# One column of each attention turn fetched row by row by SyncE, and one zero fill per pair of table groups

### Which function is being tuned?

```python
xs = (x @ Ws).reshape(n, H, C)                 # n = 12500, H = 2, C = 32
al_s = jnp.einsum('nhc,hc->nh', xs, a_s)
al_d = jnp.einsum('nhc,hc->nh', xd, a_d)
e = leaky_relu(al_s[src] + al_d[dst], 0.2)     # per edge
m = segment_max(e, dst); ex = jnp.exp(e - m[dst])
alpha = ex / segment_sum(ex, dst)[dst]
out = segment_sum(xs[src] * alpha[:, :, None], dst) + b
```

### What was edited?

In the attention layers, column 24 of slot 0 is no longer gathered by GpSimd in turns 1 to 24. During turn `it` SyncE reads the 128 ids of that column for turn `it + 1` into registers, 16 at a time (32 ids behind each of the stores of slots 0 to 3), and issues one DMA per id for one row of `table`. When all have landed, at the end of the turn, it raises `rows_here`, for which VectorE now waits in addition at slot 0. The ids are laid out beforehand, by one DMA at the start, into `row_ids`. The load of `alpha_raw` for the next turn moves behind slot 0's store. At the start, one zero fill instead of two goes ahead of the first pair and behind each pair's table writes; the remaining 17 instead of 9 follow the table.

```diff
+LATE = (ITER - PAIRS - 2) // 2
+BY_ROW = (0,)
+RG = 16
+ROW_GROUPS = (2, 2, 2, 2, 0)
+PASS_STEPS = ONE_STEP + (ITER - 1) * (J - 1) * 16
...
+            with nc.allow_non_contiguous_dma(reason="ids of whole columns, one per partition, laid in rows"):
+                for n, b in enumerate(BY_ROW):
+                    sp.dma_start(row_ids.rearrange("(i n) p -> n p i", n=len(BY_ROW))[n],
+                                 src.rearrange("(p i b j) -> b j p i", i=ITER, b=SLOTS, j=J)[b, J - 1]).then_inc(ids_turned, 16)
...
-            for n in range(EARLY):
-                zero_fill(n, n % 2)
+            zero_fill(0, 0)
...
-                        for n in range(PER_PAIR):
-                            zero_fill(it * PER_PAIR + EARLY + n, n % 2)
+                        zero_fill(it + 1, 0)
...
+            def fetch_rows(it, g):
+
+                n = g // (P // RG)
+                first = g % (P // RG) * RG
+                _, picked = nc.values_load_multi_w_load_instructions(
+                    row_ids[bass.ds(len(BY_ROW) * (it + 1) + n, 1), first:first + RG], engines=(mybir.EngineType.SP,),
+                    min_val=0, max_val=N - 1, skip_runtime_bounds_check_because="ids of nodes lie in 0..N-1")
+                for i, node in enumerate(picked):
+                    sp.dma_start(slot_rows[first + i:first + i + 1, BY_ROW[n], J - 1, :],
+                                 table[bass.ds(node, 1), :]).then_inc(rows_landed[n], 16)
+
+            def rows_are_here(n):
+                sp.wait_ge(rows_landed[n], 16 * P)
+                sp.sem_clear(rows_landed[n])
+                sp.sem_inc(rows_here[n], 1)
+
+            def fetch_step(L, it, b):
+
+                done = sum(ROW_GROUPS[:b])
+                for g in range(done, done + ROW_GROUPS[b]):
+                    if g % (P // RG) == 0:
+                        held(slot_ready, (L + 1) * CHUNKS + (it + 1) * SLOTS + BY_ROW[g // (P // RG)] + 1)
+                    fetch_rows(it, g)
...
+                def turn(it, fetching):
                     for b in range(SLOTS):
                         K = (L + 1) * CHUNKS + it * SLOTS + b
                         store_sums(K, it * JI + b * J, 0)
 
                         sums_are_stored(0, K + 1 - CHUNKS // 2)
-
+                        if fetching and b == 0:
+                            load_alphas(it + 1)
+                        if fetching:
+                            fetch_step(L, it, b)
+                    if fetching:
+                        rows_are_here(0)
...
-                    for j in range(J):
+                    for j in range(J - (b in by_row)):
                         gather(slot_rows[:, b, j, :], table, ring_ids[:, b * J + j:b * J + j + 1])\
                             .then_inc(gathered[b], 16)
...
-                with pool.Fori(0, ITER) as it:
-                    edge_turn(gat_gathered, (L + 1) * CHUNKS, it)
+                edge_turn(gat_gathered, (L + 1) * CHUNKS, 0)
+                with pool.Fori(1, ITER) as it:
+                    edge_turn(gat_gathered, (L + 1) * CHUNKS, it, BY_ROW)
...
-                        dve.wait_ge(gat_gathered[b], ONE_STEP * (L * ITER + it + 1))
+                        if b in BY_ROW:
+                            dve.wait_ge(gat_gathered[b], L * PASS_STEPS + it * (ONE_STEP - 16) + ONE_STEP)
+                            dve.sem_inc(dve_turn, 1)
+                            dve.wait_ge(rows_here[BY_ROW.index(b)], L * (ITER - 1) + it + 1)
+                        else:
+                            dve.wait_ge(gat_gathered[b], ONE_STEP * (L * ITER + it + 1))
```

More of the change, by code:

```diff
@@ L73, in build @@
         msgs = dram("msgs", (CHUNKS, P, C * J))
+        row_ids = dram("row_ids", (ITER, P), i32)
         src_ids = sb("src_ids", [P, EPP + JI], i32)
@@ L225, in build @@
         ein_loaded, msgs_stored = sem("ein_loaded"), sem("msgs_stored")
+        ids_turned = sem("ids_turned")
+        rows_landed = [sem(f"rows_landed{k}") for k in range(len(BY_ROW))]
+        rows_here = [sem(f"rows_here{k}") for k in range(len(BY_ROW))]
         sums_stored = [sem(f"sums_stored{k}") for k in range(2)]
@@ L309, in _ @@
             sp.sem_inc(alpha_free, 1)
-            EARLY, PER_PAIR = 2, 2
             def zero_fill(n, k):
@@ L344, in _ @@
             write_table(0, 0)
[L346 to L351, removed]
+            FILLED = PAIRS + 1
+            zero_fill(FILLED, 1)
+            with sp.Fori(0, LATE) as it:
+                held(zero_filled[0], 16 * (FILLED + it))
+                zero_fill(FILLED + 1 + 2 * it, 0)
+                held(zero_filled[1], 16 * (it + 1))
+                zero_fill(FILLED + 2 + 2 * it, 1)
             def load_terms(it, k):
@@ L422, in gat_layer, with load_alphas @@
                 held(firsts_written, 16 * (L + 2))
-                with sp.Fori(0, ITER) as it:
+                def load_alphas(it):
                     held(alpha_free, L * ITER + it + 1)
                     sp.dma_start(alpha_raw[:, :, :], gatd_p[:, bass.ds(it * JI, JI), :]).then_inc(alpha_loaded, 16)
+                def turn(it, fetching):
                     for b in range(SLOTS):
@@ L430, in gat_layer @@
                         sums_are_stored(0, K + 1 - CHUNKS // 2)
+                        if fetching and b == 0:
[4 more added lines that the diff above has]
+                        rows_are_here(0)
+                load_alphas(0)
+                with sp.Fori(0, ITER - 1) as it:
+                    turn(it, True)
+                turn(ITER - 1, False)
+            sp.wait_ge(ids_turned, 16 * len(BY_ROW))
+            for n in range(len(BY_ROW)):
+                sp.sem_inc(rows_here[n], 1)
             with sp.Fori(0, LAYERS) as L:
@@ L489, in gather_firsts, with edge_turn @@
                 gather(first_rows[:, 0:width], source, first_ids[:, 0:1]).then_inc(firsts_gathered, 16)
-            def edge_turn(gathered, K0, it):
+            def edge_turn(gathered, K0, it, by_row=()):
                 for b in range(SLOTS):
@@ L523, in _ @@
             edge_turn(conv_gathered, 0, 0)
-            pool.wait_ge(zero_filled[0], 16 * (ITER // 2 + 1))
-            pool.wait_ge(zero_filled[1], 16 * (ITER // 2))
+            pool.wait_ge(zero_filled[0], 16 * (PAIRS + 1 + LATE))
+            pool.wait_ge(zero_filled[1], 16 * (1 + LATE))
             pool.wait_ge(gat_zeroed, 16)
```

### What does the profiler show before the change?

How to read it: one execution, slowest core, us unless ns; L and a number is a source line. 1 busy time by engine, 2 the same in 40 slices (tenths; PEclk the granted TensorE clock), 3 DMA queues, 4 the chain that set the end, 5 groups by cost and what they waited for, 6 DMA issues and landing times. The chain is left out here.

```text
span 17730.0 us, 50363 instructions
## 1 busy us (share of the span) xinstructions
PE 515.2 (3%) x2224; PEld 314.8 (2%) x2224; DVE 5652.2 (32%) x6780; ACT 3557.9 (20%) x3492; POOL 13303.6 (75%) x13656
## 2 busy tenths in 40 slices
PE   1000000001320000000000000000001000000000
PEld 1000000000110000000000000000001000000000
DVE  1433333335842222222222222222221222222223
ACT  0211111114931111111111111111111111111111
POOL 6777777777877777777777777777777777777776
DMA  7333333334832222222222222222221222222222
GB/s 302 90 80 81 82 80 80 80 82 152 301 94 58 56 56 56 56 58 56 56 49 43 57 58 56 56 56 56 58 56 36 56 56 58 56 56 56 56 58 50
DMA packets 598129, 1347.98 MB, mean 76 GB/s; under 512 B 238801, under 2 KB 259218, under 8 KB 597474
## 3 DMA queue, kind: packets, MB, share of 16 engines
q0 software_dynamic: 428640, 459.97, 16.2%
q1 hardware_dynamic: 169472, 887.87, 13.2%
HBM read 679.96 MB, written 666.95 MB: 76 GB/s over the span
## 5 line engine op out<-in xcount | busy, mean ns | idle before, releaser
L452 POOL DMA_INDIRECT rows<-table,ring_ids x12500 | 11801.6, 944 | 3829.6 <-issue 3808.8
L1157 DVE TENSOR_TENSOR logit<-rows,alpha_e 128x50 f32<-128x50 f32 x375 | 93.2, 248 | 6677.4 <-DMA rows<-table,ring_ids 6677.4
L695 ACT ACTIVATE banks<-exps 128x825 f32<-128x825 f32 x750 | 618.1, 857 | 7132.4 <-DVE exps L1175 7132.4
L1182 DVE TENSOR_TENSOR_SCAN S<-banks,X 128x1716 f32<-128x1716 f32 x375 | 1399.3, 3731 | 28.3
L1178 DVE TENSOR_TENSOR X<-rows,banks 128x1600 f32<-128x1600 f32 x375 | 1120.0, 2987 | 755.5 <-ACT X L698 755.5
L703 ACT COPY stage_rows<-S 128x1650 f32<-128x1650 f32 x375 | 1233.2, 3289 | 0.0
L972 DVE TENSOR_TENSOR z<-rows,banks 128x1600 f32<-128x1600 f32 x125 | 373.1, 2985 | 1223.4 <-DMA rows<-table,ring_ids 1220.7
L659 ACT ACTIVATE z<-z 128x1600 f32<-128x1600 f32 x125 | 192.1, 1536 | 2114.0 <-DVE z L972 2114.0
L702 ACT COPY stage_rows<-run_max 128x50 f32<-128x50 f32 x375 | 88.7, 237 | 2628.2 <-DVE S L1182 2628.2
L964 DVE COPY X<-banks 128x64 f32<-128x64 f32 x125 | 34.8, 278 | 1435.4 <-ACT X L655 1435.4
L452 POOL DMA_INDIRECT node_rows<-sums,end_ring x392 | 389.3, 993 | 127.1 <-issue 119.9
(11 more groups left out here) (233 smaller groups left out, 4324.3 us busy)
## 6 DMA issues: line engine op xcount, KB each, us to landing
sums<-stage_rows SPq DMA_DIRECT2D x438, 850.0 KB, 3.5
rows<-table,ring_ids POOLq DMA_INDIRECT x12500
conv_dst<-z SPq DMA_DIRECT2D x25, 4000.0 KB, 26.4
ein<-conv_dst SPq DMA_DIRECT2D x125, 800.0 KB, 4.3
msgs<-z SPq DMA_DIRECT2D x125, 800.0 KB, 3.6
sums<-rows SPq DMA_DIRECT2D x62, 850.0 KB, 3.9
ein<-msgs SPq DMA_DIRECT2D x63, 800.0 KB, 5.4
rows<-msgs SPq DMA_DIRECT2D x62, 800.0 KB, 5.1
```

Of the source, the lines that this page charges most:

```text
L452: return pool.indirect_dma_start(out=out_, out_offset=None, in_=table_, in_offset=at(col))
L695: nc.scalar.activation(FP4[:, h, :, 1:J1], exps[:, 0, h, None, :].to_broadcast([P, CH + 1, J]), ACT.Exp)
L1182: v.tensor_tensor_scan(S[:, :], FP, X[:, :], 0.0, ALU.mult, ALU.add).then_inc(gat_sum, 1)
```

### How long did it take before?

| | |
|---|---|
| time, median of 3 runs | 17732.63 us (17732.28 to 17732.66) |
| profiled execution, its own time | 17731.7 us |
| its span | 17730.0 us |
| GpSimd busy | 13303.6 us (75%) |
| VectorE busy | 5652.2 us (32%) |
| ScalarE busy | 3557.9 us (20%) |
| TensorE busy | 515.2 us (3%) |
| packets of the software queue (GpSimd's) | 428640, 16.2% of the 16 DMA engines |
| packets of the hardware queue (SyncE's) | 169472, 13.2% |

### What did the forecast say?

The prediction took GpSimd's gather issue to bound the kernel where the change acts. From 17733 us it took 90 for the columns and 30 for the start, giving 17613 us, range 17580 to 17670.

### Did it help?

| | before | after |
|---|---|---|
| time, median | 17732.61 us (17732.28 to 17732.66) | 17616.26 us (17615.64 to 17617.8) |
| span of the profiled execution | 17730.0 us | 17614.7 us |
| GpSimd busy | 13303.6 us | 13228.8 us |
| packets of the hardware queue | 169472 | 191120 |

The account below looks back on a forecast made before the run.

Parts of the forecast that it names:

- Each column taken from GpSimd saves one gather of 1.25 us: Attention turns on GpSimd: one column fewer in 24 turns of 25 in 3 layers saves 72 x 1.25 = 90 us.
- The start: Before the first pass: one fill a pair lets gathers start earlier; scatters wait for fills, so 30 of 48 us remain.
- the 331: Zero fills at the start: last issued by 305 us, plus 26.4 us to landing, end about 331 us; gaps may add 10.
- SyncE's 32 rows and two id loads a step: SyncE in each attention step: 19 us of row transfers and 4 us of id loads fit into 27.1 us of waiting.
- The way to the other side: SyncE in attention turns: row transfers at 1.2 us each need 174 us a turn against 156, about 19000 us; slower 0.15.

### Why was the prediction nearly right?

The main cause of the gain: GpSimd's rate of issuing gathers sets the pace of the attention passes, and 72 of them are gone. Three passes became 96.0 us shorter (63.8 in the first two, 32.2 in the third). With the row transfers left out altogether the third pass took 3898.7 us, with them 3899.0 (both on another chip), so what took the gathers' place is free. Another 19.7 us came from the start. The time was forecast at 17613 us and measured at 17616.26, but two terms were off in opposite directions, 6 us and 10 us; that the sum came so close is partly luck.

- **Each column taken from GpSimd saves one gather of 1.25 us, 90 us in all.** Right in mechanism, 6 us too small: 72 x 1.249 = 89.9, and 96.0 were measured. In the kernel before, a small load for the next turn (`alpha_raw`) landed while GpSimd gathered; VectorE then ran a small copy and two scans, and a gather that began about 0.14 us into the scans took 1.08 to 1.09 us, as a rule, instead of 0.94. Counted over the timeline, 13, 18 and 15 gathers of 3,125 in the three passes took more than 1.06 us, and none did after the change, which moves that load ahead by four slots. 46 x 0.14 = 6.4 us is about what is to be explained. On another chip the kernel with all columns gathered had 3, 10 and 12 such gathers and the one with the fetch none, and there the passes became only 29.8, 30.9 and 31.5 us shorter. That the scans lengthen the gather was argued from the timeline; no run moved the load alone. One such meeting before:

```profile
13824.14 0.40 DVE L1147 COPY alpha_e<-alpha_e 128x2 f32<-128x2 f32 x1 [10.54 <-DMA alpha_raw<-gat_dst]
...
13824.71 0.85 DVE L1150 TENSOR_TENSOR_SCAN alpha_e<-keep,alpha_e,alpha_raw 128x125 f32<-128x125 f32 x2 [0.17 <-issue]
...
13824.85 1.09 POOL L452 DMA_INDIRECT rows<-table,ring_ids  x1 [0.30 <-issue]
```

  and the same steps after, where the gather begins later in the scans and keeps its length:

```profile
14349.39 0.94 POOL L503 DMA_INDIRECT rows<-table,ring_ids  x1 [0.30 <-issue]
...
14349.64 0.17 DVE L1199 COPY alpha_e<-alpha_e 128x2 f32<-128x2 f32 x1 [0.26 <-issue]
...
14349.98 0.85 DVE L1202 TENSOR_TENSOR_SCAN alpha_e<-keep,alpha_e,alpha_raw 128x125 f32<-128x125 f32 x2 [0.17 <-issue]
...
14350.63 0.94 POOL L503 DMA_INDIRECT rows<-table,ring_ids  x1 [0.30 <-issue]
```

- **The start: the gathers begin 48 us sooner, but the fills end no earlier, at about 331 us with perhaps 10 us of gaps, so 30 us remain.** The step that failed is this size: 19.7 us were left, because the scatters started at 352.3 us instead of about 341. That the fills would set the end was right. The first error is in the 331: it took the median time to landing, 26.4 us, for the last fill, which took 33.1. Its line in the kernel before, where it was issued at 304.0 us, and after, at 329.2 us (size, then us to landing):

```profile
conv_dst<-z SPq DMA_DIRECT2D x1, 4000.0 KB, 33.1
...
conv_dst<-z SPq DMA_DIRECT2D x1, 4000.0 KB, 21.4
```

  So the fills ended at 337.1 us before, 6 us past the 331, and at 350.6 after, 13.5 us later where 10 were allowed; the first scatter followed 1.7 us behind. What was missed in the 13.5 is that DMA engines which were full from 30 us on before now have a hole ahead of the fills' rate of 400 GB/s, whichever way: with the ids laid out at the start, a share of 0.17 from 30 to 40 us, as the first fill is issued at 37.9 instead of 28.7 us; without that layout, a share of 0.45 from 50 to 60 us, since one fill of 4 MB doesn't last until the next is issued. Moving the layout out of the start gave back only 2.7 us of the scatters' start. Part of the rest is an estimate: GpSimd now gathers beside the fills for some 37 us longer at about 28 GB/s (the rate from 360 to 370 us before, with gathers alone), about 1 MB or 2.6 us at 400 GB/s. The first gather also began at 177 instead of 167 us, as VectorE's evaluation of the search ends 11 us after GpSimd's last search gather; that cost nothing, since the fills ended later still.

- **The layout of the ids was not priced.** It moves 12,800 bytes in 4-byte pieces. It landed after 24.1 us, and the first transfer behind it held SyncE's queue for 16.08 us instead of 0.47. The hardware queue's packets rose by 191120 - 169472 = 21,648. With the layout but no row transfers they rose by 3,216, which is one for each of the 3,200 ids, and 16; the other 18,432 are two for each of 9,216 row transfers. The Trainium skill, "DMA: Bandwidth & Descriptors", section "Rules for kernel authors", says that a non-contiguous last dimension becomes one descriptor per element; the packets here agree. With two zero fills for each pair of table groups, as before the change, this transfer cost 9.7 us, with one about 2.5.

- **SyncE's 32 rows and two id loads a step, 23 us by the estimate, fit into 27.1 us of waiting.** (A step is SyncE's work behind one slot, five to a turn.) That it fits was right: 21.0 us were measured, and all 375 waits for a slot's rows ended with GpSimd's gathers. Its two parts missed in opposite directions. A row transfer followed the one before after 0.40 us, so 32 took 12.8 us and not 19. A load of 16 ids, for which no row had a price, took about 3.5 us to the next transfer, so two took 7 us and not 4; it consists of two loads, of an address and of the ids:

```profile
L431 SPq TENSOR_LOAD <-row_ids_ptr x576: 1014/1111/1542, 5304.8 to 17276.8; - x192
...
L431 SPq TENSOR_LOAD <-row_ids x576: 1901/1941/2259, 5306.3 to 17278.2; - x192
```

- **The way to the other side, that SyncE sets the pace at 174 us a turn, about 19000 us.** It did not happen, as a row transfer took 0.40 us and not 1.2, and the mechanism is real. With every row transferred three times the kernel took 20420.8 us. With every row transferred twice the time stayed (17638.2 us), but VectorE's wait for SyncE's rows grew by 1.3 us a turn, so SyncE was already the slower one.

In one turn of the kernel before the DMA engines' share was 0.25 at 57 GB/s, while GpSimd was busy 118.1 of 156.2 us and issuing in the rest: there was room on the DMA engines and none on GpSimd. The Trainium skill, "Perfetto Trace Analysis", section "DMA Instruction — SWDGE (GPSIMD)", says that the profiled end of such an instruction is when the descriptors have been generated, not when the data has moved. The trace agrees: a gather keeps GpSimd busy 0.94 us, and its rows landed 2.4 us after issue (in the run with the zero fills alone).

### What carries over to other kernels?

When one engine's issue rate bounds a loop, a queue that idles for most of each period can take over some of the same transfers at a far worse price each and still win. Here 128 transfers of one row with the loads of their ids, 84 us of SyncE's time, replaced 1.25 us of GpSimd's. Price the work against the idle time of that queue per period, less what it must wait for the loop itself (11.8 of 136 us a turn here). Then look at the waits and not only at the time: with twice the transfers the time stayed, and yet the rows came 1.3 us later each turn, hidden only because a pass ends after 25 turns; three times cost 2.8 ms. When fills are thinned out to let small writes through, count whether the one that is left lasts until the next is issued.

### What did the runs show of the hardware?

- A row transfer with an address from a register was issued by SyncE every 0.40 us, and every 0.31 us when the register was the one just used; each load of 16 ids from DRAM took 1.9 us (1901 to 2259 ns), and 1.1 us more (1014 to 1542 ns) for the address ahead of it.
- At the start, 12,800 bytes in 4-byte pieces hold up what follows on the same queue for 16 us and land after 24.1 us. Moved to where the fills are done, they landed after 10.9 us.
- A gather of 128 rows that began 0.14 us into two scans of VectorE took 1.08 to 1.09 us instead of 0.94; one that began 0.65 us into them took 0.94.
- On one chip the kernel before took 17724.3 and 17725.2 us in two executions and about 17749 us in twelve, for a reason that no run shows.
